# Router logits from raw rows with a folded router weight, in a four-stage cross-attention and mixture-of-experts kernel

**Trace summary.** The page is one execution under the profiler, slowest core; times in us unless marked ns, Lnnn a source line. Parts: engine busy times, 40 slices in busy tenths (PEclk is TensorE's granted clock), DMA queues, the critical chain, the costliest instruction groups (busy, mean ns, idle before and its releaser), DMA issues.

```text
span 195.6 us, 3007 instructions
## 1 busy us (share of the span) xinstructions
PE 153.4 (78%) x936; PEld 124.1 (63%) x936; DVE 130.7 (67%) x468; ACT 89.2 (46%) x225; POOL 85.0 (43%) x103
## 2 busy tenths in 40 slices
PE   0689698719214967989998668899999999999990
PEld 0347476615014844778886546599999899998860
DVE  3675876674978888637858599829536856653454
ACT  4333566275631224645543433225575674684300
POOL 2180572408513311101451200088768888888800
PEclk9999999966955599999999999999999999999995
DMA  4999960000510000000101200012155342133643
GB/s 116 308 277 381 374 199 0 2 0 0 168 47 0 3 0 3 0 0 27 30 27 55 84 0 0 0 33 44 17 143 131 55 116 32 23 31 28 130 116 109
DMA packets 17278, 15.20 MB, mean 78 GB/s; under 512 B 2028, under 2 KB 14848, under 8 KB 17136
## 3 DMA queue, kind: packets, MB, share of 16 engines
q1 hardware_dynamic: 14208, 13.31, 21.8%
q0 software_dynamic: 3056, 1.71, 7.3%
HBM read 12.03 MB, written 3.24 MB: 78 GB/s over the span
## 4 chain that ended last, share of the span: by engine, by line
PE 58%; DVE 24%; issue 6%; ACT 5%; DMA 4%; POOL 2%; SPq 0%; DVEq 0%; POOLq 0%; ACTq 0%
PE bank L1071 9%; PE bank L732 7%; PE bank L761 6%; PE bank L1044 5%; PE bank L1049 4%; PE bank L1045 4%; PE bank L963 4%; PE bank L1017 4%; PE bank L785 3%; PE bank L738 2%; DVE h L1297 2%; POOL out L504 1%; PE bank L1055 1%; DMA out<-x,idx_s 1%; DVE am_h L1303 1%
## 5 line engine op out<-in xcount | busy, mean ns | idle before, releaser
L1618 DVE TENSOR_TENSOR room<-bank,probsT 128x320 f32<-128x320 f32 x32 | 15.5, 488 | 17.4 <-ACT probsT L706 14.3
L1044 PE MATMUL bank<-xhl,whl 128*128 128x320 f32 x64 | 20.9, 335 | 2.3 <-DVE room L1618 1.6
L492 POOL DMA_INDIRECT keys<-z_rows,idx_g x15 | 15.2, 1010 | 15.5 <-DVE ws L1556 11.3
L504 POOL DMA_INDIRECT out<-x,idx_s x12 | 18.5, 1546 | 3.7 <-issue 3.7
L1045 PE MATMUL bank<-xhl,whl 128*128 128x320 f32 x64 | 19.2, 308 | 0.0
L1071 PE MATMUL bank<-w,room 128*128 128x128 f32 (+1 forms) x144 | 19.0, 280 | 0.0
L1071 PEld LDWEIGHTS bank<-w,room 128*128 128x128 f32 (+1 forms) x144 | 16.9, 173 | 1.8 <-issue 1.0
L706 ACT ACTIVATE probsT<-bank 128x320 f32<-128x320 f32 x32 | 14.0, 438 | 7.9 <-PE bank L1049 7.1
L504 POOL DMA_INDIRECT odd_rows<-x,idx_s x9 | 13.8, 1537 | 3.9 <-issue 2.1
L1049 PE MATMUL bank<-xhl,whl 128*128 128x320 f32 x64 | 14.7, 311 | 0.2 <-DVE xhl L1606 0.2
L1044 PEld LDWEIGHTS bank<-xhl,whl 128*128 128x128 f32 x64 | 12.0, 188 | 3.9 <-DVE room L1618 2.1
(11 more groups left out here) (256 smaller groups left out, 381.3 us busy)
## 6 DMA issues: line engine op xcount, KB each, us to landing
w<-w_T SPq DMA_DIRECT2D x8, 512.0 KB, 3.6
w<-w_T SPq DMA_DIRECT2D x8, 256.0 KB, 8.3
keysT<-ctx_T SPq DMA_DIRECT2D x1, 1024.0 KB, 8.1
keys<-ctx_keys SPq DMA_DIRECT2D x1, 768.0 KB, 6.5
odd_rows<-zero SPq DMA_DIRECT2D x8, 64.0 KB, 6.1
out<-x_wt SPq DMA_DIRECT2D x4, 128.0 KB, 1.8
z_rows<-z_a SPq DMA_DIRECT2D x4, 128.0 KB, 1.8
tqc<-odd_rows SPq DMA_DIRECT2D x1, 512.0 KB, 4.0
```

The source lines that it names most:

```text
L492: pool.indirect_dma_start(xg[0:m, g, c, :], None, z_rows, bass.IndirectOffsetOnAxis(ap=idx_g[0:m, c, ND + g:ND + g + 1], axis=0))\
L504: pool.indirect_dma_start(odd_rows if e % 2 else out_rows, bass.IndirectOffsetOnAxis(ap=idx_s[0:m, c, e:e + 1], axis=0), ye[0:m, e % 2, c, ...
L1044: pe.matmul(dst, whl[:, e % 2, 0, cols], xhl[:, e % 2, 0, :], start=True, stop=False)
L1618: dve.tensor_tensor(he[:, e % 2, c, :], bank[2 * (n % 2) + 1][:, 0:CAP], silu[:, n % 2, :], ALU.mult)\
```

**Old kernel.**

| | before |
|---|---|
| median of 3 runs | 196.6 us (196.32 to 197.52) |
| the profiled execution: time / span | 197.34 us / 195.6 us |
| TensorE busy (share of the span) | 153.4 us (78%) |
| VectorE | 130.7 us (67%) |
| ScalarE | 89.2 us (46%) |
| GpSimd | 85.0 us (43%) |
| the chain that ended last | TensorE 58%, VectorE 24%, issue 6%, ScalarE 5%, DMA 4% |

**Reference program.**

```python
mu = xf.mean(-1, keepdims=True)
var = ((xf - mu) ** 2).mean(-1, keepdims=True)
xn = (xf - mu) / jnp.sqrt(var + 1e-05) * ln_gamma + ln_beta
logits = jnp.clip(xn @ Wr.T, -CLAMP, CLAMP)          # Wr: 8 x 128
m = logits.max(-1, keepdims=True)
ex = jnp.exp(logits - m)
probs = ex / (ex.sum(-1, keepdims=True) + 1e-12)
top_p, top_i = jax.lax.top_k(probs, K)               # K = 2
...
buf = jnp.zeros((E, cap, D), x.dtype).at[e_s, pos].set(xn[t_s], mode='drop')
gu = jnp.einsum('ecd,efd->ecf', buf, W12)
```

**Modification.** The router weight, scaled by gamma, has its column mean taken off, so that products with raw rows `x3` need no mean removed: `wgb` holds `Wr*gamma` and `Wr*beta`, one product with ones sums both over the features, and `wc = wgb - sum/128`. The logits of a row are then the product, times `rstd`, plus the sum of `Wr*beta`. TensorE turns `x3` itself, and the logits are scaled on VectorE. GpSimd normalises block 2 too; block 3 is normalised by ScalarE, with bias `nmr = -mean*rstd`, and its low part is taken by VectorE behind the mask. The order on ScalarE and TensorE around the last blocks changes, and the constant products behind block 1's logits go from 3 + 1 to 2, those behind the last logits from 6 to 9. Some semaphores are merged.

```diff
-POOL_N = NB - 2
+POOL_N = NB - 1
...
+            def log_out(i):
+                bank_, col = (SMALL, S_LOG) if i < NT - TPB else (bank[1], 0)
+                return bank_[:, col + i * NE:col + (i + 1) * NE]
...
         @block.gpsimd
+            pool.wait_ge(small_in, 16)
+            for n, col in enumerate((C_GAMMA, C_BETA)):
+                pool.tensor_scalar(wgb[:, n * NE:(n + 1) * NE], sm[:, C_WR:C_WR + NE], sm[:, col:col + 1], 0.0,
+                                   ALU.mult, ALU.add).then_inc(wgb_ready, 1)
...
+            pool.wait_ge(wgs_ready, 1)
+            link(pool.tensor_scalar(wcen[:, :], wgs[:, 0:NE], -1.0 / P, 0.0, ALU.mult, ALU.add))
+            pool.wait_ge(wgb_ready, 2)
+            pool.tensor_tensor(wc[:, :], wgb[:, 0:NE], wcen[:, :], ALU.add).then_inc(wc_ready, 1)
...
         @block.scalar
                 if n >= 4:
+                    act.wait_ge(wgb_psum, 1)
+                    act.activation(wgs[:, :], bank[0][:, 0:2 * NE], ACT.Copy).then_inc(wgs_ready, 1)
                     act.wait_ge(hq_ready, 2)
...
-                if t == 1 and b == NB:
-                    rsqrt_guess("n", NT - TPB, NT, NB, scale=1.0 + EPS, bias=eps2_col)
                 if t == 1 and 2 <= b < NB + 2:
                     tiles = slice((b - 2) * TPB, (b - 1) * TPB)
-                    if b - 2 >= POOL_N:
-                        act.wait_ge(z_ready["n"], (b - 2 - POOL_N + 1) * TPB)
+                    act.wait_ge(zT_psum["n"], b - 1)
+                    act.activation(zT["n"][:, tiles, :].rearrange("p t m -> p (t m)"), bank[5][:, 0:TPB * P], ACT.Copy)\
+                        .then_inc(zT_ready["n"], 1)
+                    if b == NB:
+                        rsqrt_guess("n", NT - TPB, NT, NB, scale=1.0 + EPS, bias=eps2_col)
+                        continue
+                    if b > NB:
+                        tiles = slice((NB - 2) * TPB, (NB - 1) * TPB)
+                        act.wait_ge(z_pool["n"], (NB - 1) * TPB)
                         act.activation(zhl[:, 0, tiles, :], z["n"][:, tiles, :], ACT.Copy).then_inc(zh_ready, 1)
-                    act.wait_ge(zT_psum["n"], b - 1)
-                    act.activation(zT["n"][:, (b - 2) * TPB:(b - 1) * TPB, :].rearrange("p t m -> p (t m)"),
-                                   bank[5][:, 0:TPB * P], ACT.Identity,
-                                   bias=sm[:, C_BETA:C_BETA + 1], scale=sm[:, C_GAMMA:C_GAMMA + 1])\
-                        .then_inc(zT_ready["n"], 1)
-                    if b - 2 < POOL_N:
+                        tiles = slice((NB - 1) * TPB, NT)
+                    if b <= NB:
                         act.wait_ge(z_pool["n"], (b - 1) * TPB)
-                        act.activation(zhl[:, 0, tiles, :], z["n"][:, tiles, :], ACT.Copy).then_inc(zh_ready, 1)
+                    else:
+                        act.wait_ge(nmr_ready, 1)
+                        for i in range(NT - TPB, NT):
+                            act.activation(z["n"][:, i, :], x3[:, i, :], ACT.Identity,
+                                           bias=nmr[:, i - NT + TPB:i - NT + TPB + 1], scale=rstd["n"][:, i:i + 1])\
+                                .then_inc(z_ready["n"], 1)
+                        act.wait_ge(z_ready["n"], TPB)
+                    act.activation(zhl[:, 0, tiles, :], z["n"][:, tiles, :], ACT.Copy).then_inc(zh_ready, 1)
...
         @block.tensor
             spread_max("h", SPREAD_BANK["h"])
+            pe.wait_ge(wgb_ready, 2)
+            pe.matmul(bank[0][:, 0:2 * NE], ones, wgb[:, :], start=True, stop=True).then_inc(wgb_psum, 1)
...
-                transposes(lambda t: bank[5][:, t * P:(t + 1) * P], lambda t: z["n"][:, b * TPB + t, :], TPB)\
+                transposes(lambda t: bank[5][:, t * P:(t + 1) * P], lambda t: x3[:, b * TPB + t, :], TPB)\
                     .then_inc(zT_psum["n"], 1)
...
-                    ins = pe.matmul(SMALL[:, S_LOG + k * NE:S_LOG + (k + 1) * NE], zT["n"][:, k, :],
-                                    sm[:, C_WR:C_WR + NE], start=True, stop=True)
+                    ins = pe.matmul(log_out(k), zT["n"][:, k, :],
+                                    wc[:, :], start=True, stop=True)
...
+                if t == 1 and 2 <= b < NB:
+                    turn_rows_n(b - 2)
+                if i == NT:
+                    turn_rows_n(2)
+                    logits(1)
                 if i == NT + 1:
-                    logits(1)
-                    keep_clock(3, 0)
-                if t == 1 and 2 <= b < NB + 2:
-                    turn_rows_n(b - 2)
-                if i == NT + 1:
-                    keep_clock(1, 0)
-            logits(2)
+                    keep_clock(2, 0)
+                    logits(2)
+                    turn_rows_n(3)
             logits(3)
-            keep_clock(6, 0)
+            keep_clock(9, 0)
...
         @block.vector
+            def scale_logits(lo, hi):
+                for i in range(lo, hi):
+                    ins = dve.scalar_tensor_tensor(lraw[:, i, :], log_out(i), rstd["n"][:, i:i + 1],
+                                                   lbias, ALU.mult, ALU.add)
+                return ins
...
                     if n == NB - 1:
-                        after(normed)
-                        normalise_n(n - 1)
+                        dve.wait_ge(logits_psum, NB - 1)
+                        scale_logits(0, NT - TPB)
...
-                    elif n == NB - 1:
+                    else:
                         link(ins)
-                        normalise_n(n)
-                    else:
-                        normed = mark(ins)
+                        dve.scalar_tensor_tensor(nmr[:, :], mv["n"][:, tiles, 0], -1.0, rstd["n"][:, tiles], ALU.mult,
+                                                 ALU.mult).then_inc(nmr_ready, 1)
+                        dve.wait_ge(logits_psum, NB)
+                        link(scale_logits(NT - TPB, NT))
...
-            dve.wait_ge(logits_psum, NB)
-            link(dve.tensor_scalar(lc[:, :, :].rearrange(flat), SMALL[:, S_LOG:S_LOG + NT * NE], -CLAMP, CLAMP,
-                                   ALU.max, ALU.min))
+            link(dve.tensor_scalar(lc[:, :, :].rearrange(flat), lraw[:, :, :].rearrange(flat), -CLAMP, CLAMP, ALU.max,
+                                   ALU.min))
...
             dve.tensor_tensor(mask16[:, :, :], chosen[:, 0, :, :], chosen[:, 1, :, :], ALU.add).then_inc(mask_ready, 1)
+            last = slice(NT - TPB, NT)
+            dve.wait_ge(zh_ready, NB)
+            dve.tensor_tensor(zhl[:, 1, last, :], z["n"][:, last, :], zhl32[:, 0, last, :], ALU.subtract)\
+                .then_inc(zl_ready, 1)
```

More of the change, by code:

```diff
@@ L241, in build @@
         place_e = rt("place_e", NT, NE)
+        wgb = sb("wgb", [P, 2 * NE])
+        wc = sb("wc", [P, NE])
+        wcen = sb("wcen", [P, NE])
+        wgs = sb("wgs", [P, 2 * NE])
+        lbias = wgs[:, NE:2 * NE]
+        lraw = rt("lraw", NT, NE)
+        nmr = sb("nmr", [P, TPB])
         oh_room, z_room = oh[:, :, :].rearrange("p i s -> p (i s)"), zhl[:, :, :, :].rearrange("p n i d -> p (n i d)")
@@ L253, in build @@
         w12_in = [sem(f"w12_in{e}") for e in range(WR)]
-        w3_in = [sem(f"w3_in{n}") for n in range(NE // 4)]
+        w3_in = sem("w3_in")
         var_ready = {k: sem(f"var_{k}") for k in sites}
@@ L288, in build @@
                              "rank_psum"))
-        out_init, rows_out = sem("out_init"), sem("rows_out")
+        out_stored, rows_out = sem("out_stored"), sem("rows_out")
         pos_ready, tokens_ready, onehot_ready, slots_psum, slots_ready = (
@@ L294, in build @@
             sem(n) for n in ("xgT_psum", "xgT_ready", "gu_e", "silu_e", "h_e", "y_psum", "y_ready"))
+        wgb_ready, wgb_psum, wgs_ready, wc_ready, nmr_ready = (
+            sem(n) for n in ("wgb_ready", "wgb_psum", "wgs_ready", "wc_ready", "nmr_ready"))
         added = [sem("added_even"), sem("added_odd")]
         odd_back = sem("odd_back")
-        yh7_ready, yl7_ready, ohT_ready, comb_psum, total_ready, out_done = (
-            sem(n) for n in ("yh7_ready", "yl7_ready", "ohT_ready", "comb_psum", "total_ready", "out_done"))
+        total_ready = sem("total_ready")
         back_in = [sem(f"back_in{j}") for j in range(NB // 2)]
@@ L361, in _ @@
                     load_w12(e)
-                sp.dma_start(w3[:, e, :, :], w3_T[:, e, :, :]).then_inc(w3_in[e // 4], 16)
+                sp.dma_start(w3[:, e, :, :], w3_T[:, e, :, :]).then_inc(w3_in, 16)
             sp.wait_ge(fills_ready, 3)
             for i in range(NT):
-                sp.dma_start(odd_tok[:, i, :], zero[:, :]).then_inc(out_init, 16)
+                sp.dma_start(odd_tok[:, i, :], zero[:, :]).then_inc(out_stored, 16)
             load_w12(WR)
@@ L371, in _ @@
                 sp.wait_ge(x3_ready, b + 1)
-                sp.dma_start(out_tok[:, tiles, :], x3[:, tiles, :]).then_inc(out_init, 16)
+                sp.dma_start(out_tok[:, tiles, :], x3[:, tiles, :]).then_inc(out_stored, 16)
```

(54 more changed lines are left out.)

**Predicted.** One serial string from the last residual rows to the first expert's one-hots was taken to bound the kernel; 1.6 us won at the clip less about 0.4 us for a subtraction nets about 1.2 us, giving 195.4 us, range 194.2 to 196.8.

**After the run.** Run time went down by 0.62%.

In the first series (20 executions of each kernel) the changed kernel took 197.09 us on the median (194.28 to 199.85), the kernel before 197.5 us (196.12 to 199.77). The ratio is 0.9938, with a 95% interval of 0.991 to 0.9967: faster by 0.6%, or 1.2 us. This ratio is formed from the fast executions alone, the ones within 1.5% of their kernel's quickest, which keeps 10 of the changed kernel's 20 and 18 of the other's; over all 20 the medians are 0.4 us apart and the means 0.15 us (197.21 and 197.36). The profiled execution took 196.29 us, its span is 194.2 us (195.6 before).

The account below looks back on a forecast made before the run.

Parts of the forecast that it names:

- turning raw rows: Router, last block: TensorE's transposes, copy and logits run beside the statistics, last logits near 109.4 us instead of 111.64.
- an unbroken string of small steps: Last residual rows to first expert's one-hots: one serial string sets the time and no engine is full.
- The clip of the logits: On VectorE, the later leg after the change: clip at about 110.1 us instead of 111.68, so 1.6 us earlier.
- the low-part subtraction behind the mask: VectorE, between mask and weights: gives about 0.4 us back to the string.
- The sum: Router's string: 1.6 us won at the clip, about 0.4 us given back, net about 1.2 us or 0.6%.
- the nine constant products behind the logits: TensorE: about 4.3 us from 109.4 to 113.7, against a mask at about 113.5, hidden under VectorE's subtraction.
- The strongest way to slower: GpSimd's block-2 work stalls small VectorE operations beside the refinement, giving about 197.4 us; slower by over 1%: chance 0.14.
- what is won here should reach the end: Behind the router's string: almost unbroken TensorE work, then scatters, so the net of about 1.2 us should arrive.

**Why the prediction was right in its sum and wrong about what follows it.**

The main cause of the measured outcome: turning raw rows takes 1.24 us out of the router's serial string, and a fall of TensorE's granted clock right behind it stretches the first dispatch (the 16 products that collect the first expert's rows) from 2.58 to 3.75 us and gives 1.17 us of it back. Most executions of the changed kernel have such a fall somewhere in their span.

- The prediction said that an unbroken string of small steps sets the time here, and that turning raw rows lets transposes, copy and logits run beside the statistics. This was right. The clip of the logits was put 3.5 us behind the last residual rows and starts 3.48 us behind them (5.07 before). With the last turning alone held back until VectorE had finished rstd, the clip went back to 5.19 us (some 0.4 us of it by a lower clock) and the kernel to 1.2% above the kernel before.
- It priced the low-part subtraction behind the mask at 0.4 us; it takes 0.42 us, and the stretch from mask to slot numbers grew from 0.80 to 1.17 us. The sum was 1.2 us, and the string to the slot numbers is 1.24 us shorter (8.97 to 7.73). With the subtraction given back to GpSimd the string was 7.82 us long: the wait moved ahead of the mask.
- It said that the nine constant products behind the logits hide behind the mask. They do at full clock: with six, the string is 7.72 us long. Where the clock had fallen ahead of them, with the last turning held back, they took 6.70 us in place of 4.13, and the rank came late.
- The strongest way to slower was to be stalls of VectorE beside GpSimd. One came, 0.65 us for an operation whose neighbours take 0.16, and the sum stood all the same, for the kernel before has one as long there (0.70 us). The Trainium skill's page "SBUF — State Buffer", in the section "Who interferes with whom", says that a VectorE operation with two inputs in SBUF and a GpSimd operation that reads SBUF exclude each other until the first has finished; the trace agrees (the stalled one has two such inputs, and ends as GpSimd's ends).
- The step that failed is the sentence that what is won here should reach the end, since the chain behind is almost unbroken TensorE work. The time of that work was taken as fixed. In the first trace of the changed kernel its first piece, the 16 dispatch products, took 3.75 us instead of 2.58, because the granted clock fell from 1.00 to 0.50 within it, after 2.4 us in which TensorE had been busy for 0.36 us. The last scatter was then issued 78.08 us behind the last residual rows, against 78.12 in an execution of the kernel before with an equally early start, and both spans are 194.2 us. Where constant products filled that pause and no fall followed, the last scatter was issued 76.87 us behind the rows: all 1.24 us arrived where the clock held (76.91 with a second set in the next pause). The prediction asked whether the constant products delay the rank, and not what the pause behind them does to the clock.
- That this is no accident of one execution is shown by all of them: 23 of 30 executions of the changed kernel have a mean granted clock under 0.93 of full speed over the span, against 17 of 57 of the kernel before (8 of 10 against 4 of 23 in the series that has both). At 0.93 or more the changed kernel took 195.5 us on the mean (7 executions) and the kernel before 197.1 (40); below, 197.6 and 198.1. These differences of 1.6 and 0.4 us are rough, since the groups also mix executions with an early and a late start, 1.3 us apart (last section).
- That the forecast, 195.4 us or 0.6% less, agrees with the first series' ratio of 0.9938 (0.991 to 0.9967) is in good part luck. Over all executions the medians are 0.4 us apart in that series (197.09 and 197.5) and 0.1 us in the second (197.26 and 197.37), whose ratio is 0.9983 (0.9952 to 1.0015). The sum was right for the string and not for the time.
- That TensorE's pauses bring the falls: in all four traces of the changed string with the pause ahead of the dispatch left open (two of the changed kernel, one with six constant products, one with the subtraction on GpSimd) the dispatch took 3.53 to 3.97 us, and in all three with constant products in it 2.58 us; with a second set in the next pause as well, 11 of 12 executions stayed at 0.93 or more. The Trainium skill's page "TensorE: Matmul & The Clock Gate", in the section "The HAM clock gate (the "warmup" mystery)", says that the clock has two levels and follows how busy the engine has been; the windows agree, with 1.00 and 0.50.
- What stays open: why the changed string meets the fall so often, when the kernel before has a pause of about 2.2 us in the same place and kept its clock in both traces. Taking away the three added constant products (none of four executions with six is at 0.93) or the subtraction behind the mask (1 of 12 without it) does not cure it. Open too is why the kernel with both pauses filled was not faster: its mean is 197.2 us. Its one trace has the gain up to the issue of the last scatter (76.91 us behind the rows) and then loses 1.8 us in that scatter's landing (4.34 us against 2.52).

**What to carry to other kernels.**

A shorter wait ahead of TensorE is not all won: look at what TensorE does in the pause that is left, and at the granted clock of the first work behind it. Price that work at both levels. And compare many executions by their mean granted clock, and traces whose starts are alike, before a difference of half a per cent is given to a change.

**What the runs showed of the hardware that was not expected.**

The first 18 us of this program come in two forms, with the same instructions: in one, TensorE's products are at full rate from about 13 us on, in the other only from about 17.3 us. The same eight products in the timeline of the first trace of the kernel before, and in that of the changed kernel:
```profile
15.56 1.88 PE L785 MATMUL bank<-keys,probsT 128*128 128x128 f32 x8
```
```profile
15.01 1.16 PE L815 MATMUL bank<-keys,probsT 128*128 128x128 f32 x8 [0.57 <-ACT probsT L584]
```
The early form leads by 1.27 us at 18 us, as much as the change takes out of the string. Both forms were seen with the kernel before (1.88 us in one trace, 1.16 in the other) and with the changed kernel and its variants (1.16 us in six traces, 2.07 and 2.08 in two). The windows read a granted clock of 1.00 there in both, so that only the durations tell them apart.
